# Linear attention: the numerator is multiplied by the first reciprocal on DVE, the refinement last on POOL, and the second numerators are made between the third and fourth query unit

**Profiler page.** How to read it: one execution, slowest core, us unless ns; L and a number is a source line. 1 busy time by engine, 2 the same in 40 slices (tenths; PEclk the granted TensorE clock), 3 DMA queues, 4 the chain that set the end, 5 groups by cost and what they waited for, 6 DMA issues and landing times.

```text
span 1345.9 us, 35226 instructions
## 1 busy us (share of the span) xinstructions
PE 1140.9 (85%) x14100; PEld 836.0 (62%) x14100; DVE 873.0 (65%) x1800; ACT 761.4 (57%) x1240; POOL 417.8 (31%) x451
## 2 busy tenths in 40 slices
PE   2999999999999778997988888888888888888762
PEld 2888888888888645565565565565565555555431
DVE  2666766766676435667667767767867766867623
ACT  3766676667667245646555555555655655555520
POOL 3121212112121112324524524524424434434313
PEclk9999999999999889999999999899999999999965
DMA  5423333342433221222142142133133123121001
GB/s 203 143 103 133 118 116 127 107 140 93 140 105 129 95 106 54 64 97 85 58 133 85 53 134 87 53 110 110 53 102 118 53 91 125 57 88 54 7 32 63
DMA packets 59053, 128.58 MB, mean 96 GB/s; under 512 B 4080, under 2 KB 45552, under 8 KB 50816
## 3 DMA queue, kind: packets, MB, share of 16 engines
q1 hardware_dynamic: 58304, 125.79, 27.7%
q0 software_dynamic: 704, 2.17, 0.5%
HBM read 73.42 MB, written 54.53 MB: 95 GB/s over the span
## 4 chain that ended last, share of the span: by engine, by line
PE 53%; DVE 22%; issue 12%; POOL 7%; ACT 4%; DMA 1%; SPq 1%; DVEq 0%; ACTq 0%; POOLq 0%
PE bank L1142 9%; PE bank L925 7%; PE bank L1128 6%; PE bank L998 4%; PE bank L914 4%; PE bank L916 4%; PE bank L915 4%; DVE stab L752 3%; DVE negc L659 3%; DVE bst L848 3%; POOL ef L385 3%; DVE oT L790 2%; DVE bst L829 2%; PE bank L1177 2%; ACT kq L453 2%
## 5 line engine op out<-in xcount | busy, mean ns | idle before, releaser
L925 PE MATMUL bank<-pbH,kq 64*128 64x256 f32 x2048 | 231.6, 300 | 52.8 <-DVE stab L752 47.0
L925 PEld LDWEIGHTS bank<-pbH,kq 64*128 64x128 f32 x2048 | 174.5, 189 | 100.9 <-DVE stab L752 59.1
L549 ACT ACTIVATE e<-bank 128x1024 f32<-128x1024 f32 x128 | 124.1, 1021 | 174.0 <-PE bank L1114 174.0
L474 ACT ACTIVATE ef<-bank,negc 128x1024 f32<-128x1024 f32 x128 | 143.0, 1117 | 74.9 <-DVE negc L659 74.1
L659 DVE TENSOR_REDUCE negc<-bank 128x1 f32<-128x1024 f32 x128 | 150.5, 1218 | 15.3 <-PE bank L925 15.0
L752 DVE TENSOR_REDUCE stab<-bank 128x16 f32<-128x1024 f32 x128 | 152.6, 1213 | 11.8 <-PE bank L925 11.8
L1142 PE MATMUL bank<-wos,oT 128*128 128x256 f32 x512 | 129.9, 399 | 23.7 <-DVE oT L790 23.7
L925 PE MATMUL bank<-pbN,kq 64*128 64x256 f32 x1024 | 146.6, 282 | 0.0
L366 POOL TENSOR_TENSOR vw<-vw 128x512 f32<-128x512 f32 x64 | 81.6, 1275 | 192.2 <-ACT vw L571 192.2
L1142 PEld LDWEIGHTS bank<-wos,oT 128*128 128x128 f32 x512 | 97.6, 198 | 44.7 <-DVE oT L790 31.7
L337 POOL COPY xsum<-xsp 128x2 f32 (+1 forms) x32 | 5.9, 184 | 340.4 <-ACT xHL L446 340.4
(11 more groups left out here) (161 smaller groups left out, 2680.4 us busy)
## 6 DMA issues: line engine op xcount, KB each, us to landing
xsplit<-xHL SPq DMA_DIRECT2D x32, 1024.0 KB, 4.8
xHL<-xsplit SPq DMA_DIRECT2D x32, 1024.0 KB, 4.9
xs<-in_xt SPq DMA_DIRECT2D x32, 512.0 KB, 5.6
xs<-in_x SPq DMA_DIRECT2D x32, 512.0 KB, 5.9
out<-ef SPq DMA_DIRECT2D x16, 1024.0 KB, 9.1
bias_rows<-bhl SPq DMA_DIRECT2D x32, 128.0 KB, 1.7
bst<-bias_rows SPq DMA_DIRECT2D x128, 16.0 KB
wvsum<-in_wvs POOLq DMA_DIRECT2D x1, 512.0 KB, 7.0
```

The source lines that it names most:

```text
L474: act.activation(ef[par][:, t, :].rearrange("p (g e f) -> p e g f", g=EH, e=2), bank[:, b:b + 2, :].rearrange("p e (g f) -> p e g f", g=EH ...
L549: act.activation(e2[g][:, 2 * jj:2 * jj + 2, :], bank[:, 2 * jj:2 * jj + 2, :], ACT.Exp).then_inc(s["be"], 1)
L925: last = pe.matmul(bank[:, b + e, cols_], k_[h_, g, rows_], p_[h_, :], start=n == 0, stop=n == 2)
```

**Old kernel.**

| | before |
|---|---|
| median of three runs | 1347.51 us (1346.36 to 1348.71) |
| profiled execution, its own time | 1347.7 us |
| its span in the trace | 1345.9 us |
| PE busy | 1140.9 us (85%) |
| DVE busy | 873.0 us (65%) |
| ACT busy | 761.4 us (57%) |
| POOL busy | 417.8 us (31%) |
| mean granted PE clock | 0.962 |
| `rowmax` (L752), DVE | 128 of 1213 ns |
| reciprocal times correction (L366), POOL | 64 of 1275 ns |
| residual (L348), POOL | 32 of 2372 ns |
| second pass, 560 to 1265 us | PE 607.5, DVE 495.3, ACT 397.4, POOL 281.0 us busy |

**Computes.**

```python
# B, N, E, H, D, M = 16, 1024, 256, 16, 16, 64; KERNEL_EPS = 1e-4
def softmax_kernel(data, proj, is_query):
    data_n = data * d ** (-0.25)
    ratio = proj.shape[0] ** (-0.5)
    dd = einsum('bhnd,md->bhnm', data_n, proj)
    diag = 0.5 * sum(data_n * data_n, axis=-1, keepdims=True)
    stab = max(dd, axis=-1, keepdims=True) if is_query else max(dd)
    return ratio * (exp(dd - diag - stab) + KERNEL_EPS)

def attention(x):
    q, k, v = (split_heads(x @ W.T + b) for W, b in ((Wq, bq), (Wk, bk), (Wv, bv)))
    qf, kf = softmax_kernel(q, proj, True), softmax_kernel(k, proj, False)
    k_sum = sum(kf, axis=-2)
    d_inv = 1.0 / einsum('bhnm,bhm->bhn', qf, k_sum)
    context = einsum('bhnm,bhnd->bhmd', kf, v)
    out = einsum('bhnm,bhmd,bhn->bhnd', qf, context, d_inv)
    return merge_heads(out) @ Wo.T + bo

def group_attention(x):      # rows in 64 groups of 16 per batch, all 64 are selected
    groups = mean of each 16 rows
    Q, K, V = groups @ Wq, groups @ Wk, groups @ Wv   # 16 heads of 16
    out_g = (softmax(Q K^T / 4) V) @ Wo
    return each row of out_g repeated for the 16 rows of its group

x = layernorm(x + attention(x))
x = layernorm(x + group_attention(x))
```

**Patch.** DVE now multiplies the numerator by the unrefined reciprocal directly behind the check, with both banks then free, and POOL multiplies the result by the correction into `oT`. PE makes the second half's numerator and denominator between query units 2 and 3. The steps of the group attention and of the context are placed anew around it on PE, DVE and ACT. The amount of arithmetic is the same. (Conditions such as `if k.b` are left out of the diff.)

```diff
 # POOL
 def bnorm(d, g):
     pl.wait_ge(s["bru"], 2 * d + g + 1)
-    pl.tensor_tensor(nrec[g], nrec[g], rden[g], ALU.mult).then_inc(s["brm"], 1)
+    pl.wait_ge(s["bna"], 2 * d + g + 1)
+    need(pl, "byr", 2 * d)
+    pl.tensor_tensor(oT[:, g, :], nrec[g], rden[g], ALU.mult).then_inc(s["bot"], 1)
 # ACT, step2
     x1_out(c - 2, k.x1, par, 16 * i + 4 * r - 20, [2, 3])
-    f3(k.f3)
+    bln(d, 1)
+    brec(d, 1)
     pl1(c - 2)
-    bln(d, 1)
+    f3(k.f3)
     bias(c)
-    brec(d, 1)
+    bnewton(d, 1)
     pl2(c - 2, par)
     query(k.n, k.npar, 0)
     f4(k.f3)
-    bnewton(d, 1)
     query(k.n, k.npar, 1)
 # DVE
-def bnorm(d, g):
-    dve.wait_ge(s["brm"], 2 * d + g + 1)
-    need(dve, "byr", 2 * d)
-    dve.scalar_tensor_tensor(oT[:, g, :], bank[:, NB, :], ssum[:, g:g + 1], nrec[g], ALU.add,
-                             ALU.mult).then_inc(s["bot"], 1)
+def bnum(d, g):
+    dve.wait_ge(s["brt"], 2 * d + g + 1)
+    dve.scalar_tensor_tensor(rden[g], bank[:, NB, :], ssum[:, g:g + 1], rden[g], ALU.add,
+                             ALU.mult).then_inc(s["bna"], 1)
 # DVE, step2
     rowmax(c, 0)
-    f2b(k.f3)
     bcheck(d, 0)
+    bnum(d, 0)
     rowmax(c, 1)
+    f2b(k.f3)
     rowmax(c, 2)
-    bnorm(d, 0)
     rowmax(c, 3)
+    bcheck(d, 1)
+    bnum(d, 1)
     bias(c)
-    bcheck(d, 1)
     query(k.n, k.npar, 0)
     query(k.n, k.npar, 1)
-    bnorm(d, 1)
     f5(k.f3)
     f1(k.f1)
     bz(d, 1 - par, 0)
+    k1(k.ctx)
     f6(k.f3, 0, k.xf)
-    k1(k.ctx)
     k2(k.ctx)
 # PE, numden (and k2 on DVE, f6 on PE): the banks count as read with the numerator product
-    need(pe, "bot", 2 * c + g)
+    need(pe, "bna", 2 * c + g)
 # PE, step2
     query_unit(c, par, 2)
-    f3(k.f3)
+    numden(c - 1, 1)
     query_unit(c, par, 3)
     pl1(c - 2, k.x1, par, k)
-    numden(c - 1, 1)
+    f3(k.f3)
     bias(c, k)
```

More of the change, by code:

```diff
@@ L168, in performer_kernel @@
             kcp kcs kcd k1r k1d k2r k2d
-            bdd be bnr bln brc brt bru brm bot byr bz bst bve bve0 brs brs0 bx1 plr pld p2r p2d
+            bdd be bnr bln brc brt bru bna bot byr bz bst bve bve0 brs brs0 bx1 plr pld p2r p2d
             f1r f1q f1d f2r f2m f2s f2e f2t f2n f2a f3r f3d f4r f4d f5r f5d f5l f6r f6z f6st f6ve f6ve0 f6rs f6rs0 f6o gsum""".split()
@@ L594, in step2 @@
                     x1_out(c - 2, k.x1, par, 16 * i + 4 * r - 20, [2, 3])
+                if k.b:
+                    bln(d, 1)
+                    brec(d, 1)
+                if k.p:
+                    pl1(c - 2)
                 if k.f3 is not None:
                     f3(k.f3)
-                if k.p:
-                    pl1(c - 2)
-                if k.b:
-                    bln(d, 1)
                 if k.a:
@@ L744, in k2 @@
                 dve.wait_ge(s["k2r"], b + 1)
-                need(dve, "bot", 4 * b)
+                need(dve, "bna", 4 * b)
                 dve.tensor_copy(ssum[:], bank[:, MB, 0:4]).then_inc(s["k2d"], 1)
@@ L858, in step2 @@
                     rowmax(c, 0)
+                if k.b:
+                    bcheck(d, 0)
+                    bnum(d, 0)
+                if k.a:
+                    rowmax(c, 1)
                 if k.f3 is not None:
                     f2b(k.f3)
-                if k.b:
-                    bcheck(d, 0)
                 if k.a:
-                    rowmax(c, 1)
                     rowmax(c, 2)
-                if k.b:
-                    bnorm(d, 0)
-                if k.a:
                     rowmax(c, 3)
-                    bias(c)
                 if k.b:
                     bcheck(d, 1)
+                    bnum(d, 1)
+                if k.a:
+                    bias(c)
                 if k.q:
@@ L883, in step2 @@
                     bz(d, 1 - par, 0)
+                if k.ctx is not None:
+                    k1(k.ctx)
                 if k.f3 is not None:
@@ L1250, in f6 @@
                 elif k.b:
-                    pe.wait_ge(s["bot"], 2 * k.c)
+                    pe.wait_ge(s["bna"], 2 * k.c)
                 else:
@@ L1266, in step2 @@
                     query_unit(c, par, 2)
-                if k.f3 is not None:
-                    f3(k.f3)
+                if k.b:
+                    numden(c - 1, 1)
                 if k.a:
@@ L1272, in step2 @@
                     pl1(c - 2, k.x1, par, k)
-                if k.b:
-                    numden(c - 1, 1)
+                if k.f3 is not None:
+                    f3(k.f3)
                 if k.a:
```

**After the run.** New time over old: 0.9674, so faster.

The changed kernel took 1304.02 us (median of four runs, 1301.9 to 1305.4), the kernel before 1348.06 us: a ratio of 0.9674 (95% interval 0.9656 to 0.9692), 44 us less. The profiled execution has a span of 1303.1 us where it was 1345.9. The forecast was 1316 us, and the time lies 1 us above the lower end of its range.

A forecast was written before the change was run, and what follows sets the result against it. PE was taken as nearly full in the second pass, with only its idle time to save: 1.8 us plus 0.6 us, 14 times 2.4 is 33 us, less 2, giving 1316 us, range 1303 to 1337 us.

The forecast's parts named there:

- the bias of a group step starts 1.2 us earlier: Group step on PE: second numerators start near 920.6 us instead of 924.19, so the bias starts near 924.9, 1.2 us earlier.
- POOL as last multiplier, with the 1.2 us above, brings the projection of a group step 1.8 us forward: End of group step: POOL's list brings oT to 930.8 us; projection had started at 932.7; 1.8 us in all.
- masking the context earlier gives 0.6 us: Group step: making the masked context one 0.6 us DVE operation earlier gives back about 0.6 us of PE's wait.
- no gain in the other steps: Steps without group work: last row maximum still ends about 5.7 us after the first, where the bias starts today.
- The strongest case for a slower kernel: Last row maximum 1.1 us later in 18 other steps, 0.6 us left per group step: about 1359 us; slower: chance 0.07.
- 14 times 2.4 us, less 2 for slips: Whole second pass: 2.4 us saved in each of 14 group steps, 33 us, less 2 us for small slips.

**Why the prediction was right, and where it was short.**

The main cause of the 44 us: the numerator is multiplied by the first reciprocal right behind the check, so both PSUM banks are free early. PE can then make the second numerators between the third and fourth query unit, in a stretch in which it otherwise waits for row maxima, the group scores are ready when their turn comes, and POOL makes the last product in time. PE's waits for the scores (15.4 us) are gone, those for `oT` fell from 17.6 to 2.3 us. The wait for the masked context (9.5 us) is gone too, by the masking that moved forward on DVE; with the masking late again 7.8 us of it are back.

Neither the new products nor the new order does it alone. The kernel took 1304.0 us with both (1348.1 before), 1358.2 us with the new products in the old order, 1478.5 us with the new order and the old products, and 1356.7 us with everything but the place of the numerators (ACT's order fitted to it; 9.4 us of that are a late copy on ACT). The prices of single steps do not add up: taken back one at a time from the changed kernel, the place of the numerators costs 52.6 us, the place of the scores 31.6, POOL as last multiplier 23.2 and the place of the masking 9.6, far more together than 44. Whether the new places of scores and masking bring something in the kernel before, with nothing else changed, was not run.

- **Forecast: the bias of a group step starts 1.2 us earlier.** Right in mechanism, 1.06 us measured. The waits for the group scores, 15.4 us in all before, are gone. The forecast's own terms add up to a bias at 924.6 us, not 924.9, and the row before has it at 925.93, not 926.1; the two slips nearly cancel. With the scores first again this stretch was 25.75 us instead of 24.60 and the kernel took 1335.7 us; that stretch explains about 16 of the 31.6 us, falls of the clock a good part of the rest, and 8 us at the two ends of the pass were not taken apart.
- **Forecast: POOL as last multiplier, with the 1.2 us above, brings the projection of a group step 1.8 us forward.** Right: 1.06 + 0.95 = 2.0 us measured. POOL's list ran as summed, only a little earlier (second half of `oT` done 5.8 us behind the bias). With that product on DVE the projection came 0.9 us later and the kernel took 1327.3 us.
- **Forecast: masking the context earlier gives 0.6 us.** Right, 0.59 us. With it late again the kernel took 1313.6 us.
- **Forecast: no gain in the other steps.** Nearly: they lost 0.28 us each, since the fourth unit waits behind the numerators; their bias now waits 0.75 us for the last row maximum. The strongest case for a slower kernel had priced that delay at 1.1 us; it is small because PE had idled there anyway. With the numerators behind the fourth unit PE waited 75.4 us for row maxima at the query units, against 30.6 us.
- **Forecast: 14 times 2.4 us, less 2 for slips.** This is the step that fell short. The multiplication itself held: the 13 pairs in the middle brought 30.2 us, 2.32 each, and one more group step makes 32.5 (a pair is one group step and one other; undisturbed it takes 48.40 us where it took 50.72). But it counted only the steady pairs and put the ends at nothing, without a reason. Up to the bias product of the fifth step of the second pass the kernel gained 7.7 us and behind the last bias product 4.9 us, some 10 us more than the one group step in them, and that is 10 of the 12 us between 1316 and 1304. In the early steps PE lacks the group work that fills its time, and the chain from numerators over reciprocal and correction to `oT` is bare: the first projection of one had waited 2.22 us for `oT` and waits no more. The new products bring this by themselves: with them in the old order the same two ends are 6.3 and 3.8 us shorter than before, although the middle is 11.9 us longer.

What the forecast did not see at all is PE's granted clock. It falls for short stretches, often in the 16 matmuls for denominators and numerators of one half, which then take over 2.3 us instead of 1.93 (slow numerators below). In the middle it was luck that it did no harm: over the 13 pairs the kernel stands 5.8 us above 13 undisturbed pairs both before and after, with 5 and 4 slow numerators of 52. At the start it even helped: the eight matmuls of the early projection took 3.59 us before and take 1.89 now, and one early step took 26.60 us before instead of 25.06, with the clock at 0.50 between 577.8 and 580.5 us. So the 10 us are in part a clock that fell less, and with the time only 1 us inside the range of 1303 to 1337 us, some luck was in it. The clock is also a large part of why the partial changes lose: 16 slow numerators of 52 with the new products alone, 26 with the new order alone.

**What to carry to other kernels.**

When a step is taken apart by list order and by early release of a buffer, ask of each alone what it would do: here one is a loss of about 10 us, the other of 130 us, and both together a gain of 44 us. Moving work into a stretch in which the busiest engine waits can pay more than the wait shows, where that engine's clock falls less often with it (4 slow numerators of 52 against 14 with the numerators moved back). Sum the steady steps, but also walk once through the first steps and the tail: with less other work in them, a shorter chain brings more there than in the middle. Moving an operation on one engine also means looking where its consumer stands in another engine's list (that was overlooked in one run here and cost 40 us of waits).

**What the runs showed of the hardware.**

PE's clock fell for single stretches in steps whose waits were each only 0.5 to 1.6 us long. In the changed kernel this happened too, now and then. Here the last two lines are the 16 matmuls for denominators and numerators of one half, which take 1.93 us at full clock:

```profile
945.01 0.39 PE L925 MATMUL bank<-pbH,kq 64*128 64x256 f32 x2 [1.40 <-DVE stab L753]
...
946.54 1.82 PE L1128 MATMUL bank<-e,denS 128*32 128x512 f32 x8 [0.54 <-DVE vw L790]
948.10 1.97 PE L1128 MATMUL bank<-e,ctxS 128*32 128x512 f32 x8
```

The granted clock of that stretch, between two at or near full clock (bounds; length; busy us of PE, weight loads, DVE, ACT, POOL; clock; DMA):

```profile
942.00:946.50 4.50, 2.59 (x36) 2.18 (x36) 4.40 (x11) 2.45 (x5) 3.65 (x8) 1.00 0.00 0
946.60:950.00 3.40, 3.40 (x18) 0.56 (x18) 2.85 (x4) 2.14 (x5) 1.55 (x2) 0.52 0.00 0
950.00:953.00 3.00, 2.83 (x52) 1.98 (x48) 1.90 (x3) 2.30 (x4) 3.00 (x2) 0.98 0.00 0
```

The stretch ahead has PE busy 2.59 of 4.50 us. At the same place of an earlier group step (893.5 to 898.0 us) PE was busy 2.68 of 4.50 us, with the same two waits, and its clock stayed at 1.00, so these waits alone do not settle whether it falls. Nearly the whole difference between undisturbed and disturbed steps (24.60 and 26.26 us from bias product to bias product) is in the two lines of the 16 matmuls. The mean granted clock over the middle of the run was 0.99 after, 0.98 before, 0.94 with the products alone and 0.90 with the order alone, in the order of their times; but it was 0.95 in the kernel with the numerators behind the fourth unit and the unfitted ACT order, which took 1396.2 us, so the clock is not the whole of it. What decides whether a given step is hit was not isolated.
